# Graph attention on one core: a stream of turns ahead of TensorE's first work, and kept rows ahead of statistics

**Trace summary.** How to read it: one execution, slowest core, us unless ns; L and a number is a source line. 1 busy time by engine, 2 the same in 40 slices (tenths; PEclk the granted TensorE clock), 3 DMA queues, 4 the chain that set the end, 5 groups by cost and what they waited for, 6 DMA issues and landing times.

```text
span 1700.4 us, 34429 instructions
## 1 busy us (share of the span) xinstructions
PE 1635.7 (96%) x14113; PEld 1507.9 (89%) x14113; DVE 1257.9 (74%) x2383; ACT 1189.3 (70%) x1517; POOL 70.1 (4%) x169
## 2 busy tenths in 40 slices
PE   7986769999999999999999999999999999999988
PEld 7976769999999999999999999999999999999977
DVE  5679787777777867778777878677787778776642
ACT  2569787777777777777776777777777777777322
POOL 1210000000000000000000000000000000000000
PEclk9987889999999999999999999999999999999999
DMA  8996998888888888988888888988888898888010
GB/s 209 234 220 167 251 257 208 205 207 206 201 213 206 192 212 204 212 202 201 207 205 212 199 203 198 214 205 207 206 206 199 206 215 191 209 199 199 26 38 25
DMA packets 175501, 330.49 MB, mean 194 GB/s; under 512 B 21168, under 2 KB 21360, under 8 KB 173296
## 3 DMA queue, kind: packets, MB, share of 16 engines
q1 hardware_dynamic: 104688, 198.24, 47.5%
q10 hardware_dynamic: 70656, 130.06, 34.0%
HBM read 311.41 MB, written 16.81 MB: 193 GB/s over the span
## 4 chain that ended last, share of the span: by engine, by line
PE 88%; DMA 4%; DVE 4%; ACT 2%; issue 1%; SPq 0%; ACTq 0%; POOL 0%; DVEq 0%
PE acc L755 19%; PE acc L757 19%; PE turn L799 7%; PE turn L801 7%; PE turn L800 7%; PE rowp L812 7%; PE rowp L811 7%; PE rowp L810 7%; DMA adj_ring<-in_adj 3%; PE rowp L700 3%; PE turn L682 2%; PE turn L788 1%; ACT byte_ring L561 1%; DMA xrows<-in_x 1%; PE turn L778 1%
## 5 line engine op out<-in xcount | busy, mean ns | idle before, releaser
L755 PE MATMUL acc<-uv,edges 128*128 128x195 bf16 x4096 | 743.2, 251 | 20.2 <-DVE edges L1036 15.1
L757 PE MATMUL acc<-uv,signs 128*128 128x195 bf16 x4096 | 741.1, 251 | 0.0
L561 ACT ACTIVATE byte_ring<-adj_ring 128x2048 int8<-128x2048 int32 x246 | 467.1, 1899 | 41.0 <-DVE edges L1010 21.7
L755 PEld LDWEIGHTS acc<-uv,edges 128*128 128x128 fp8e4 x4096 | 407.8, 100 | 85.0 <-issue 60.2
L571 ACT ACTIVATE signs<-srows,sd_tab 128x512 int8<-128x512 f32 x549 | 433.3, 868 | 20.6 <-PE acc L757 20.6
L757 PEld LDWEIGHTS acc<-uv,signs 128*128 128x128 fp8e4 x4096 | 406.5, 99 | 1.0
L603 ACT ACTIVATE m_f<-turn,c 128x256 f32<-128x256 f32 x256 | 121.2, 473 | 364.6 <-PE turn L801 364.4
L799 PE MATMUL turn<-h,w1h 128*128 128x256 f32 x1024 | 302.5, 295 | 3.2 <-DVE h L1132 3.2
L801 PE MATMUL turn<-h,w1l 128*128 128x256 f32 x1024 | 289.1, 282 | 0.0
L800 PE MATMUL turn<-h,w1h 128*128 128x256 f32 x1024 | 288.9, 282 | 0.0
L1137 DVE TENSOR_TENSOR m_l<-m_f,m_h 128x256 fp32r<-128x256 f32 x256 | 107.6, 421 | 182.4 <-ACT m_h L604 182.3
(11 more groups left out here) (122 smaller groups left out, 1499.4 us busy)
## 6 DMA issues: line engine op xcount, KB each, us to landing
adj_ring<-in_adj SPq DMA_DIRECT2D x496, 256.0 KB, 4.1
adj_ring<-in_adj ACTq DMA_DIRECT2D x488, 256.0 KB, 5.2
xnext<-in_x SPq DMA_DIRECT2D x32, 512.0 KB, 7.1
out_rows<-xrows SPq DMA_DIRECT2D x32, 512.0 KB, 6.1
adj_ring<-in_x SPq DMA_DIRECT2D x28, 256.0 KB, 7.8
uv<-in_adj SPq DMA_DIRECT2D x24, 256.0 KB, 14.0
srows<-f_src_rows SPq DMA_DIRECT2D x16, 256.0 KB, 6.2
adj_more<-in_adj SPq DMA_DIRECT2D x16, 256.0 KB, 12.5
```

Source lines behind the costliest of these rows:

```text
L561: act.activation(byte_ring[:, at, :].bitcast(I8), adj_ring[:, slot, :], ACT.Sign, scale=-1.0, bias=0.5)\
L755: pe.matmul(acc[:, s, 0:PART], eb[:, (b // 4) % 2, b % 4, P * s:P * s + P, k], uv[:, c, 0:PART], start=(c == 0), stop=(c == NT - 1), skip_ ...
L757: mm = pe.matmul(acc[:, s, PART:2 * PART], sbm[:, b % CR, P * s:P * s + P, k], uv[:, c, PART:2 * PART], start=False, stop=(c == NT - 1), s ...
```

**Timings so far.**

- median of 3 runs: 1697.41 us (1692.28 to 1699.72)
- profiled execution: 1702.37 us, span 1700.4 us
- PE busy: 1635.7 us, 96%
- DVE, ACT, POOL busy: 74%, 70%, 4%
- DMA: 330.49 MB, 194 GB/s
- last kept rows of the first stage (start): 111.60 us
- first masked product: 122.89 us

**Reference program.**

```python
h = _layernorm(x, ln1_g, ln1_b)
Wh = h @ W                                  # 8192 x 64
f_src, f_dst = Wh @ a[:64, 0], Wh @ a[64:, 0]
e = f_src[:, None] + f_dst[None, :]
e = jnp.where(e >= 0, e, 0.2 * e)
att = jax.nn.softmax(jnp.where(adj > 0, e, MASK_VAL), axis=1)
x = x + (att @ Wh) @ fc_w.T + fc_b
h2 = _layernorm(x, ln2_g, ln2_b)
m = jax.nn.gelu(h2 @ fc1_w.T + fc1_b, approximate=False) @ fc2_w.T + fc2_b
return x + m
```

**Patch.** TensorE waits for the two constants as before, and then runs 40 transposes of the constant `ones` into the banks of `acc`, which nothing reads before they are overwritten, and only then the weight sums. In VectorE's loop of the first stage `keep_wh` of piece b stands ahead of `stats` of piece b + 2 instead of behind it. `SUB` is 4 and `P` is 128.

```diff
@@ -83,6 +83,7 @@
     BYTES = 2
+    WARM = 40
     CR = 4
@@ -717,6 +718,8 @@
             pe.wait_ge(const_made, 2)
+            for i in range(WARM):
+                pe.transpose(acc[:, i % SUB, 0:P], ones[:], ident[:])
             weight_sums()
             pe.wait_ge(xin_landed[0], 64)
             turn_x(0, 0, 0)
@@ -1197,13 +1200,13 @@
             for b in range(NBL):
+                keep_wh(b, b % 4)
                 if b + 2 < NBL:
                     stats(b + 2, (b + 2) // 4, (b + 2) % 4)
                 if b in EARLY_TURN:
                     turn_piece(0, EARLY_TURN[b])
                 if b in EARLY_SIGNS:
                     own_signs(0, EARLY_SIGNS[b])
-                keep_wh(b, b % 4)
                 if b == 1:
                     split_fc()
```

**Forecast.** TensorE at half clock paces the first 112 us, loads of x towards the end. An early 5 to 6 us plus a late 4 end the projection 9 to 10 us earlier, with nothing absorbed: 1688 us, range 1680 to 1696.

**After the run.** Run time stayed within half a per cent, down by 0.4%.

| | before | after |
|---|---|---|
| median | 1699.62 us (20 runs, 1692.28 to 1706.29) | 1692.37 us (20 runs, 1686.61 to 1698.29) |
| profiled execution | 1702.37 us, span 1700.4 us | 1691.95 us, span 1690.0 us |
| last kept rows of the first stage (start) | 111.60 us | 101.87 us |
| first masked product | 122.89 us | 113.59 us |

The ratio of the times is 0.996, with an interval of 0.9947 to 0.9972: the kernel is 7.25 us faster by the medians.

The account below looks back on a forecast made before the run.

Parts of the forecast that it names:

- The outcome with the larger chance: Whole kernel: faster by over 0.5%, chance 0.55.
- the one with 0.42: Whole kernel: time within 0.5% of before, chance 0.42; slower had 0.03.
- the turns bring full clock before they end: Kernel start: 40 dense turns bring full clock before ending between 8.5 and 10.2 us; 0 to 2 us lost.
- full clock comes at 29.8 us without the turns: First stage before the change: TensorE reaches full clock only at about 29.8 us, after 20 us of work.
- 5 to 6 us of the early gain: Before 29.8 us: about 5.5 steps shorten by 1.18 us each, 6.5 us; less the late start, 5 to 6 us.
- 4 of the late one: Late first stage: VectorE's new order removes waits and half clock; of 1.1 + 2.1 + 3.5 us, 4 counted.
- late start: Weight sums, now beginning at 8.33 us, are delayed 0 to 2 us by the 40 turns.
- the loads bind once TensorE is earlier: Late first stage: x of 93.3 us lands some 5 us earlier, TensorE waits for it, part of half clock stays.
- nothing behind the stage absorbs the gain: Behind the projection: the stage moves as a whole and the next pass is TensorE's, so 9 to 10 us remain.
- The adjacency loads of the first passes: Loads at 170 to 250 us: in the strongest contrary case they absorb the rest of the gain, giving 1699 us.

**Why the prediction was right, and where its size was off.**

The forecast was 1688 us, from 1680 to 1696, against 1697.4 us of three runs: 9.4 us of gain, with 0.55 on more than 0.5%. The kernel took 1692.37 us, 7.25 us less than 1699.62, or 0.4%: the direction, the place and the range held, and the gain was three quarters of the forecast. The outcome with the larger chance, more than 0.5%, did not come; the one with 0.42 did. The three runs of the base also lay 2.2 us below the median of 20, so that 4.4 us lie between the two times.

**The main cause.** The first stage, which projects x, ends earlier, and what lies behind moves with it. Its last rows are kept at 101.87 us instead of 111.60, 110.10 and 106.31 us in three executions of the kernel before. Two things bring this. The constant turns make TensorE run at full clock from its first weight sums (1.11 instead of 1.95 us), so that buffers come free and loads start sooner (DMA share 1.04 instead of 0.71 at 20 to 30 us): with the turns alone and the old order the kernel took 1693.71 us against 1699.67, 6.0 us less. The new order of VectorE takes away TensorE's waits for kept rows of 1.15 and 2.07 us and the half clock behind the second: alone it took 1695.85 us, 3.8 us less.

How the 7.25 us are shared is open. The intervals of the turns alone (0.995 to 0.9982), the order alone (0.9964 to 0.9998) and both (0.9947 to 0.9972) overlap, and do not tell whether the two gains add up. At the end of the stage the traces speak for the order: four executions with the old one kept their last rows at 106.31 to 111.60 us, 106.90 with the turns among them, and four with the new one at 100.90 to 104.91. With the new order in place the turns show nothing there: 100.90 us without them and 101.87 with 8, where the clock rose at 20 and 22.5 us, against 101.87 with 40. The medians still favour 40 turns, by about 3.5 us over the order alone. Either executions with a later rise, of which none was traced with the new order, lose it in the stage, or it arises between the stage and the second pass, or it is in part noise; no run decides this.

**That the turns bring full clock before they end, at little or no delay** was right. 40 turns took 6.40 us, not the 8.5 us of half clock throughout, and ended at 8.10 us, before W was ready: no loss. With 8 turns TensorE idled 4.67 us, the sums took 1.98 us, and full clock came at 22.5 us. The Trainium skill, "TensorE: Matmul & The Clock Gate", Part 1, says of the gate that "the default state is throttled, and activity releases the throttle"; the traces agree with both halves: eight turns at the very start took 1.97 us, about half clock, and forty took 6.40.

**That full clock comes at 29.8 us without the turns** is the step that failed. It was read off one execution as if it belonged to the kernel. Two more executions of the same kernel had the rise at 15 us and at about 32.2 us, and took 1695.61 and 1702.18 us; the one that the forecast was built on took 1702.37 us, 2.75 us above its kernel's median. Against that one the stage gained 9.7 us, as forecast with 9 to 10, and the whole 10.4; against the execution with the early rise the stage gained only 106.31 - 101.87 = 4.4 us. The 7.25 us of the medians lie between. The same page of the Trainium skill, same part, says that the number of matmuls before the rise changes from run to run of one kernel; the three executions, with 15, 29.8 and 32.2 us, agree.

**That 5 to 6 us of the early gain and 4 of the late one reach the end** had the right sum and the wrong terms. In the profiled pair TensorE was 9.3 us ahead at piece 4, not 5 to 6: the first projection started 2.1 us earlier, by the faster weight sums and first turns, which the forecast did not count, and six steps, not 5.5, brought 7.1 us, with no late start to take off. At piece 14 it was only 4.2 us ahead, because the x of pieces 11 and 14 landed only 4.1 and 4.8 us earlier; the last two pieces gave 5.5 us, where 4 was counted for all that the order brings. That the loads bind once TensorE is earlier was foreseen; it came sooner, at piece 11, where TensorE waited 0.56 and 1.80 us and then ran at half clock to 77 us. With 120 turns, which put the sums 9.4 us later, the stage ended 3.0 us later: TensorE's start has little hold on the end when x comes late.

**That nothing behind the stage absorbs the gain** held in the profiled pair: the stage is 9.7 us shorter and the last move of attention rows stands 10.5 us earlier. The adjacency loads of the first passes, named as what could absorb it, did not. It is not shown to the microsecond: over all eight profiled executions the time from the last kept rows to the end lies between 1589.2 and 1593.4 us (time less start of the last kept rows), with a mean of 1590.3 for the four with the old order, whose stages end latest, and 1591.7 for the four with the new one. Whether one or two microseconds of a shorter stage are paid back is open.

**What to carry to other kernels.**

Where TensorE idles at the start for a small operand, a dense stream of throwaway turns can fill the time until the operand is ready. It cost nothing here (6.40 us in 8.33 us of idleness), and in all three executions traced with 40 or 120 turns the first sums ran at full clock; a stream of 8 did not do it. In a loop that both serves the engine that sets the pace and waits for a load, do what serves that engine before the wait. And before a sum is built on where the clock rose in one execution, look at that execution's own time against the median: the one behind this forecast of 9.4 us lay 2.75 us above it.

**What the runs showed of the hardware that was not expected.**

- TensorE's same stream of turns and projections, busy without a gap above 1 us from 11 us on, met full clock at 15, 20, 22.5, 29.8 or 32.2 us in five executions of three kernels. Dense work alone does not tell when.
- A wait of two microseconds may or may not cost the clock. After 2.07 and 2.31 us of idleness in two executions of the kernel before, and after 2.43 us with the turns alone, TensorE ran at half clock for 7 to 13 us, and after 1.80 us in the kernel after for 6 us; after 2.05 us in a third execution of the kernel before, and after 1.85 us with the turns alone, it kept full clock. Behind the wait of 2.43 us stood five steps of 2.46 us instead of 1.28, which cost 5.9 us on top of the wait.
- The granted clock in the stretches of the first 30 us reads 1.00 in the kernel before, while a projection takes 1.81 us there and 1.00 us at full clock. At the start the durations tell the clock, and that column does not:

```profile
20.00:22.00 2.00, 2.00 (x12) 2.00 (x12) 1.97 (x5) 0.60 (x1) 0.78 (x1) 1.00 1.04 310
...
98.00:100.00 2.00, 2.00 (x13) 2.00 (x12) 1.98 (x4) 1.32 (x2) 0.64 (x1) 0.53 1.06 240
```

These are two stretches of the kernel before with nearly the same number of matmuls (12 and 13 in 2 us), the first marked 1.00 and the second 0.53.
